# Two convolution layers with group norm on eight cores: who issues the stores of the output

### What is the reference?

```python
def reference(x, L0_conv_weight, L0_conv_bias, L0_conv_offsets, L1_conv_weights):
    # x: (64, 64, 112, 112) f32; _gn: group norm, 32 groups of 2 channels
    # layer 0: each channel of the normed x is read at its own (dh, dw), zero outside, then a 64x64 product
    x = x + _L0_conv_ref(_gn(x), L0_conv_weight, L0_conv_bias, L0_conv_offsets)
    # layer 1: a 64x64 product with 8 weights in each row
    x = x + _L1_conv_ref(_gn(x), L1_conv_weights)
    return x
```

### What was edited?

The function `store` of SyncE and its calls are gone, and with them the order between loads and stores. ScalarE issues the store of a chunk on its own queue right after the evacuation of the chunk's last group, once that evacuation's semaphore has counted. The loads still wait for the stores of the image that held the buffer, and SyncE waits at the end for all stores.

```diff
             def load(n):
                 ...
-            def store(n):
-                for j, (first, end) in enumerate(CHUNK_GROUPS):
-
-                    sp.wait_ge(l1_evacuated, n * GROUPS + end)
-                    sp.dma_start(out_images[n, :, chunk_span(j)], image(n)[:, chunk_span(j)]) \
-                        .then_inc(stored[n % IMAGE_BUFS][j], 16)
-
@@
                     sp.wait_ge(gathered[(n - 1) % SHIFT_BUFS][0], 16 * ((n - 1) // SHIFT_BUFS + 1))
                 load(n)
-
-                if n + 1 >= IMAGE_BUFS and n + 1 < IMAGES:
-                    store(n + 1 - IMAGE_BUFS)
-
-            sp.wait_ge(gathered[(IMAGES - 1) % SHIFT_BUFS][CHUNKS // 2 - 1], 16 * ((IMAGES - 1) // SHIFT_BUFS + 1))
-            for n in range(IMAGES - IMAGE_BUFS, IMAGES):
-                store(n)
@@ def layer1(t), ScalarE
                 act.wait_ge(l1_filled, t + 1)
                 nc.scalar.activation(group(image(n), g), products_in(slot_of(1, t)), ACT.Identity,
                                      bias=bias1[:, n % 2, :]).then_inc(l1_evacuated, 1)
+                j = chunk_of(g)
+                if g == CHUNK_GROUPS[j][1] - 1:
+
+                    act.wait_ge(l1_evacuated, t + 1)
+                    act.dma_start(out_images[n, :, chunk_span(j)], image(n)[:, chunk_span(j)]) \
+                        .then_inc(stored[n % IMAGE_BUFS][j], 16)
```

### What does the profiler show before the change?

The page is one execution under the profiler, slowest core; times in us unless marked ns, Lnnn a source line. Parts: engine busy times, 40 slices in busy tenths (PEclk is TensorE's granted clock), DMA queues, the critical chain, the costliest instruction groups (busy, mean ns, idle before and its releaser), DMA issues.

```text
span 242.3 us, 2019 instructions; the slowest of 8 cores (240.0 to 242.3 us)
## 1 busy us (share of the span) xinstructions
PE 195.3 (81%) x530; PEld 97.9 (40%) x530; DVE 170.9 (71%) x483; ACT 121.3 (50%) x187; POOL 35.6 (15%) x45
## 2 busy tenths in 40 slices
PE   0512993488799999999999993799967999999940
PEld 0512441333444554454455441344423544555510
DVE  4477299859998999899799961959739988723000
ACT  2020155033575776575675660556607765686640
POOL 2930060060033014000320000500023000000000
PEclk9985599689999999999999999689999999999996
DMA  6999999999999999999999999999999999999994
GB/s 100 302 331 333 328 334 342 310 344 304 321 331 331 308 340 367 330 327 289 302 339 308 322 333 290 336 320 319 289 311 314 346 408 344 347 350 352 348 360 178
DMA packets 13611, 77.45 MB, mean 320 GB/s; under 512 B 1696, under 2 KB 1824, under 8 KB 13600
## 3 DMA queue, kind: packets, MB, share of 16 engines
q1 hardware_dynamic: 9504, 51.63, 63.4%
q0 software_dynamic: 4096, 25.69, 34.1%
HBM read 51.63 MB, written 25.69 MB: 319 GB/s over the span
## 4 chain that ended last, share of the span: by engine, by line
PE 44%; DMA 32%; DVE 16%; SPq 2%; ACT 1%; issue 1%; DVEq 0%
PE slot L534 42%; DMA out<-images 19%; DMA images<-in_x 12%; DVE images L459 6%; DVE bn L376 5%; PE mean_ps L578 1%; DVE shifted L451 1%; PE stats_ps L565 1%; ACT images L292 1%; DVE shifted L447 1%; SPq L219 1%; PE stats_ps L571 1%; SPq L226 1%; ACT square_out L282 0%; DVE moments L380 0%
## 5 line engine op out<-in xcount | busy, mean ns | idle before, releaser
L534 PE MATMUL slot<-shifted,w_scaled 128*128 128x448 f32 x224 | 97.1, 567 | 9.4 <-DVE images L459 6.5
L534 PE MATMUL slot<-images,w_scaled 128*128 128x448 f32 x224 | 94.5, 562 | 0.0
L459 DVE SCALAR_TENSOR_TENSOR images<-slot,bias,images 128x896 f32<-128x896 f32 x56 | 64.0, 1143 | 21.6 <-PE slot L534 21.4
L292 ACT ACTIVATE images<-slot,bias 128x896 f32<-128x896 f32 x56 | 56.2, 1006 | 36.3 <-PE slot L534 30.2
L376 DVE BATCH_NORM_STATS2 bn<-images 128x6 f32<-128x448 f32 x112 | 62.3, 612 | 15.0 <-DMA images<-in_x 15.0
L282 ACT ACTIVATE square_out<-images,shift_guess 128x896 f32<-128x896 f32 x56 | 57.9, 1034 | 27.2 <-DVE images L459 27.2
L534 PEld LDWEIGHTS slot<-shifted,w_scaled 128*128 128x128 f32 x224 | 41.7, 196 | 47.2 <-issue 33.5
L534 PEld LDWEIGHTS slot<-images,w_scaled 128*128 128x128 f32 x224 | 43.6, 198 | 39.9 <-issue 39.7
L269 POOL DMA_INDIRECT shifted<-in_x,index x32 | 30.5, 955 | 144.6 <-issue 73.1
L297 ACT ACTIVATE small<-small 128x1 f32<-128x1 f32 x16 | 3.2, 203 | 37.3 <-DVE small L409 19.9
L578 PE MATMUL mean_ps<-x_stats_g,w_scaled 128*128 128x1 f32 x32 | 6.0, 256 | 8.1 <-DVE w_scaled L424 5.1
(11 more groups left out here) (42 smaller groups left out, 58.3 us busy)
## 6 DMA issues: line engine op xcount, KB each, us to landing
images<-in_x SPq DMA_DIRECT2D x24, 896.0 KB, 12.8
out<-images SPq DMA_DIRECT2D x24, 896.0 KB, 14.7
images<-in_x SPq DMA_DIRECT2D x8, 448.0 KB, 15.4
out<-images SPq DMA_DIRECT2D x8, 448.0 KB, 15.8
shifted<-in_x,index POOLq DMA_INDIRECT x32, 13.2
params<-in_parameters SPq DMA_DIRECT2D x1, 239.0 KB, 3.4
offs<-in_offsets SPq DMA_DIRECT2D x1, 1.0 KB, 1.8
```

The lines of the kernel that those rows point to most:

```text
L292: nc.scalar.activation(group(image(n), g), products_in(slot_of(1, t)), ACT.Identity, bias=bias1[:, n % 2, :]).then_inc(l1_evacuated, 1)
L459: V.scalar_tensor_tensor(group(image(n), g), products_in(slot_of(0, t)), bias0[:, n % 2, :], group(image(n), g), ALU.add, ALU.add, accum_o ...
L534: ins = nc.tensor.matmul(into[:, k, :], weight, from_[:, k, :], start=True, stop=True)
```

### What were the times without the change?

| | before |
|---|---|
| time, median of 3 runs | 250.06 us (249.82 to 250.35) |
| span of the profiled execution, slowest core | 242.3 us (other cores from 240.0) |
| TensorE busy | 195.3 us, 81% |
| VectorE busy | 170.9 us, 71% |
| ScalarE busy | 121.3 us, 50% |
| moved by DMA | 77.45 MB, mean 320 GB/s |
| of it written | 25.69 MB |

### Did it help?

The edit cost 8.1% of the run time.

The changed kernel took 270.69 us (median of 4 runs, 269.76 to 270.87) where the kernel before took 249.99 us: a ratio of 1.081 by the runs of both, 95% interval 1.078 to 1.084. It is 20.7 us slower, beyond the forecast range of 245 to 263 us. The span of the profiled execution grew from 242.3 to 267.6 us, by 25.3 us and so by more than the time; positions read from the two traces lie some 5 us further apart than the times do.

A forecast was written before the change was run, and what follows sets the result against it. Bound by full DMA engines to 212 us, then TensorE while held stores drain. Reads ending about 226 us, less 3, plus 28 us gave 251 us of span against 242.3; half taken back, +5 us: 255 us, 8 in 10 between 245 and 263.

The forecast's parts named there:

- the end of the reads: All loads and gathers landed: 72 MB at 315 to 326 GB/s, about 226 us, less 3 us.
- the tail: After the last gather: 13 TensorE groups, 20 us, plus statistics chain, last evacuation and a last store; 28 us in all.
- What bounds the kernel: DMA engines full up to 212 us; TensorE nearly without a gap from 184 to 233.07 us while held stores drain.
- stores that lag: Before the last read lands: stores trail the evacuations by a chunk, so 3 us less.
- my own sum: Whole span: reads' end plus the work after the last gather, 251 us where it was 242.3.
- the lone store at the end: After the last evacuation: one store draining alone, about 5 us.
- The discount: On the span's growth: half taken back, as engines may be less full and some loads come sooner; leaves +5 us.
- The rival, faster through separate queues: Loads of images 5 to 7 freed from stores, mixed rate 350 GB/s: about 244 us; chance of faster 0.27.
- ScalarE's cost: On ScalarE: 32 store issues at 0.6 us, 19 us, off the path until the last 12 groups; under 1 us.

### Why was the prediction wrong: close on the end of the reads, wrong on the tail?

I had forecast 255 us, slower by 5 us, and 245 to 263 us 8 times in 10; it was 270.69 us against 249.99 us, slower by 20.7 us.

**The cause.** The stores run ahead of the reads that TensorE waits for. The kernel before held the stores of images 3 to 7 back until half of the last image was gathered, and wrote them while TensorE finished. The change writes them as they are ready, while loads and gathers are still short of bandwidth. When TensorE computed the product of the last image's statistics, 17.66 MB had been stored instead of 9.98, and at 313 GB/s the difference takes 24 us; that product came at 221.50 instead of 194.94 us. Behind it the span has 46.1 us in the changed kernel and 47.4 us in the kernel before, so the end moves with it. Shown from both sides, each beside the kernel before on the same chip: with ScalarE still issuing every store, but at about the old moments, the kernel took 1.010 of the time before; with SyncE issuing them, but early, 1.067; the change itself, run again, 1.083. Left out of the changed kernel (265.49 us), the stores of images 3 and 4 gave back 15.6 us, and those of images 6 and 7, as many bytes, 3.9 us; these two are single runs on another chip, on which the kernel before is 0.2 us slower.

**What bounds the kernel: right.** I had named full DMA engines, and behind them a stretch in which TensorE works while the held stores drain. Between 195 and 240 us the kernel before moved 15.71 MB on the queue of its loads and stores, at 350 GB/s, and the last load had landed by about 190 us. (The 77.45 MB that I gave for the time up to 212 us are those of the whole span.)

**The end of the reads: close, in part by luck.** I had put it at 226 us, less 3 for stores that lag, so 223, from 72 MB at 315 to 326 GB/s. The product of the last load's statistics ran at 221.50 us. But the rate was lower, 313 GB/s on average, and so were the bytes: 69.29 MB, since 8.0 MB of stores were still open and not 5.5. The two errors offset each other.

**The tail: the step that failed.** The tail is the time from the last reads to the end. I counted it from the last gather, as 13 groups of TensorE and 8 us more: 28 us. Measured from the statistics product of the last image to the end of the span: 46.1 us, with 24 groups still to do, 23 of them in the chain of waits. The last load lands at 219.43 us, and the last gather, issued at 201.6 us, lands by about 226 us at the latest (at most 23.4 us to landing): load and gather end nearly together. And TensorE's fixed order puts the statistics product of image 7 ahead of the last group of image 6's layer 0, all of layer 0 of image 7, and what layer 1 still owes, 16 groups and not 12. I should have asked what the *first* work behind the last bytes is, not what the last gathered chunk alone still needs. The kernel before shows the number: 242.3 - 194.94 = 47.4 us. With the measured tail my own sum gives 223 + 46 = 269 us of span, against 267.6 measured. That the sum fits so well is not a test of the time: the spans differ by 25.3 us, the times by 20.7. Two smaller terms: the lone store at the end took 4.1 us and not 5, and after the wait for the last load TensorE's granted clock was 0.55 of full speed, so the first 8 matmuls took 5.81 us instead of 3.11; I had no term for that.

**The discount: a second failure, of its own.** My sum said 251 us of span, 8.7 more than before; I halved that because stores and loads in separate queues might keep the engines less full or let loads come sooner. No row stood behind the half. The engines' share stayed at 0.99 to 1.00 up to 212 us, and when the changed kernel issued the loads of image 7 some 23 us sooner its time did not move (265.50 against 265.49 us).

**The rival, faster through separate queues: did not come.** I had given 0.27 to a faster kernel: loads that no longer wait behind stores, and a mixed rate of 350 GB/s. Loads do leave SyncE's queue of stores behind, but the stores share all 16 engines with them, and the last load took 37.2 us to land where the last ones had taken at most 14.5. Between 80 and 180 us of the changed kernel the three queues moved nearly the same:
```profile
DMA packets 5479, 31.53 MB, mean 315 GB/s; under 512 B 623, under 2 KB 623, under 8 KB 5475
...
q0 software_dynamic: 1715, 10.82, 36.9%
q1 hardware_dynamic: 1854, 10.14, 36.4%
q10 hardware_dynamic: 1906, 10.52, 25.4%
```
An image of 3.2 MB in each stream then takes 30 us at 105 GB/s; the statistics products came 28 to 33 us apart, where 22.5 us was TensorE's pace in the kernel before, while it had few stores under way. The 350 GB/s that I had hoped to carry over belonged to a stretch in which, from 195 us on, stores ran alone; the mix stayed at 315. The Trainium skill, page "DMA: Bandwidth & Descriptors", section "Queues, rings and completion order", says that each DMA engine takes turns between the queues it has work for, a packet at a time. The 10.1 to 10.8 MB of the three queues agree with it, but do not show it: each image needs the same 3.2 MB in each stream, so equal amounts would also come of any even pace. Nor is a queue of its own for the stores needed for the loss: with loads and stores in one queue of SyncE, and the stores early, the kernel took 1.067 of the time before.

**ScalarE's cost: right that it is small, too high in size.** I had taken 19 us for 32 issues, nearly all off the path. An issue took 0.34 us, not 0.6. The wait for its own evacuation shows up as a new wait of the squares behind it, 11.6 us in 24 places, which is not in the chain of waits behind the last load:
```profile
ACT square_out L268 <- ACT images L278: 11.6, 24, 0.8
```

### What carries over to other kernels?

When the DMA engines are full, a store that nobody waits for should stay behind every read that someone does wait for; hold it, in the buffers that there are, until the compute tail, where the DMA engines would otherwise be idle for half of the time (busy 0.45 of it here). To price a change of order, sum the bytes that now pass ahead of the last awaited read, divide by the measured rate, and add the whole tail from the first work behind that read, taken from the trace (here 46 us) and not built up from the last piece. Which engine issues the stores, on which queue, and how early the loads are issued were small things here beside that: 1 to 2% together, and nothing measurable for the loads.

### What I had not expected of the hardware

- Loads of the last image issued some 23 us sooner landed no sooner: the slowest load took 63.1 us to land instead of 37.1, and the kernel took the same time within 0.1 us.
- TensorE's granted clock fell where TensorE waited for loads: 0.89 and 0.84 of full speed in the stretches from 115 and from 180 us, where the kernel before had 0.95 and 1.00, and the same 530 matmuls were busy 202.6 us instead of 195.3. A wait so costs more than itself: after the last one, of 4.9 us, the clock was 0.55 and 8 matmuls took 2.7 us longer.
